# Cross-attention in transposed form in front of a mixture of experts

**Trace summary.** The page is one execution under the profiler, slowest core; times in us unless marked ns, Lnnn a source line. Parts: engine busy times, 40 slices in busy tenths (PEclk is TensorE's granted clock), DMA queues, the critical chain, the costliest instruction groups (busy, mean ns, idle before and its releaser), DMA issues.

```text
span 120.7 us, 1875 instructions
## 1 busy us (share of the span) xinstructions
PE 113.7 (94%) x490; PEld 76.8 (64%) x490; DVE 103.7 (86%) x248; ACT 53.6 (44%) x96; POOL 17.2 (14%) x34
## 2 busy tenths in 40 slices
PE   6998899999899799999999999999999999999990
PEld 2362377798787596666766766766757757667630
DVE  0699998849749998998999889999889999898991
ACT  4140494455171897967343235343244352244210
POOL 0319980000804500000000000000000000000300
PEclk9999999999859999999999999999999999999999
DMA  3688700000000001306984463144443154100202
GB/s 95 232 251 238 300 1 3 5 0 0 0 0 0 0 5 60 124 14 231 247 255 166 145 189 127 40 144 146 165 165 139 39 140 147 44 0 0 87 0 87
DMA packets 8598, 12.16 MB, mean 101 GB/s; under 512 B 1248, under 2 KB 4080, under 8 KB 8592
## 3 DMA queue, kind: packets, MB, share of 16 engines
q1 hardware_dynamic: 8304, 11.78, 30.6%
q10 hardware_dynamic: 288, 0.31, 0.8%
HBM read 11.50 MB, written 0.59 MB: 100 GB/s over the span
## 4 chain that ended last, share of the span: by engine, by line
PE 79%; DVE 12%; DMA 3%; issue 2%; POOL 1%; ACT 0%; DVEq 0%; POOLq 0%
PE bank L936 20%; PE bank L909 11%; PE bank L907 11%; PE bank L908 11%; PE bank L808 6%; PE bank L787 4%; PE bank L799 3%; DMA x_sb<-in_x 3%; PE bank L831 2%; DVE xl L371 2%; PE bank L900 2%; DVE sg L515 2%; PE bank L891 1%; POOL rstd L307 1%; PE bank L842 1%
## 5 line engine op out<-in xcount | busy, mean ns | idle before, releaser
L685 ACT ACTIVATE ge<-bank,b_sb 128x512 f32<-128x512 f32 x32 | 21.9, 686 | 37.6 <-PE bank L909 37.6
L907 PE MATMUL bank<-xh,w1h 128*128 128x512 f32 x64 | 37.0, 577 | 0.0
L936 PE MATMUL bank<-sg,w2s 128*128 128x512 f32 x62 | 31.8, 594 | 0.0
L492 DVE TENSOR_SCALAR bt<-bank,b1p 128x512 f32<-128x512 f32 x32 | 23.9, 749 | 4.2 <-PE bank L909 4.2
L909 PE MATMUL bank<-xh,w1l 128*128 128x512 f32 x64 | 25.2, 394 | 0.0
L908 PE MATMUL bank<-xlo,w1h 128*128 128x512 f32 x64 | 24.9, 389 | 0.0
L515 DVE SCALAR_TENSOR_TENSOR sg<-ge,pg 128x512 f32<-128x512 f32 x31 | 21.6, 698 | 0.3
L500 DVE SCALAR_TENSOR_TENSOR pg<-bt,gates 128x512 f32<-128x512 f32 x30 | 20.5, 684 | 0.0
L908 PEld LDWEIGHTS bank<-xlo,w1h 128*128 128x128 f32 x64 | 12.1, 189 | 8.2 <-issue 6.7
L907 PEld LDWEIGHTS bank<-xh,w1h 128*128 128x128 f32 x64 | 12.0, 188 | 8.1 <-DVE bt L492 6.3
L936 PEld LDWEIGHTS bank<-sg,w2s 128*128 128x128 f32 x62 | 11.4, 188 | 3.9 <-DVE sg L515 0.8
(11 more groups left out here) (102 smaller groups left out, 126.2 us busy)
## 6 DMA issues: line engine op xcount, KB each, us to landing
gates<-gate_rows SPq DMA_DIRECT2D x28, 256.0 KB, 3.4
w_sb<-in_w SPq DMA_DIRECT2D x4, 512.0 KB, 5.2
w2s<-in_w SPq DMA_DIRECT2D x16, 64.0 KB, 2.1
x_sb<-in_x SPq DMA_DIRECT2D x2, 256.0 KB, 3.4
out<-o_sb SPq DMA_DIRECT2D x1, 256.0 KB, 2.0
out<-o_sb SPq DMA_DIRECT2D x2, 128.0 KB, 1.8
cx<-in_ctx ACTq DMA_DIRECT2D x1, 160.0 KB, 3.3
pk<-in_first ACTq DMA_DIRECT2D x1, 138.5 KB, 3.9
```

The lines of the kernel that those rows point to most:

```text
L492: nc.vector.tensor_scalar(bt[j % NS][:], HB[j % 2][:], b1p[:, bass.ds(e, 1)], LIMIT + 1.0, ALU.add, ALU.min).then_inc(bt_made, 1)
L685: nc.scalar.activation(ge[j % NS][:], HA[j % 2][:], ACT.Gelu_apprx_sigmoid, bias=b1_sb[:, bass.ds(e, 1)]).then_inc(ge_made, 1)
L907: nc.tensor.matmul(dst[:], w1h[s][:, cols], xh[:, b], start=True, stop=False)
L936: nc.tensor.matmul(ACC[b][:], w2s[s][:], sg[j % NS][:], start=False, stop=last, skip_group_check=True).then_inc(down_done, 1)
```

**Old kernel.**

| what | value |
|---|---|
| time, median of 3 runs | 121.79 us (121.78 to 122.26) |
| the profiled execution: its time, its span | 122.27 us, 120.7 us |
| mean granted TensorE clock | 0.986 of full speed |
| busy: TensorE, VectorE, ScalarE, GpSimd | 113.7, 103.7, 53.6, 17.2 us |
| score products, L787: 16 records (two for each product) | 608 ns each on average |
| maximum L395, subtraction L400, 8 each | 684, 682 ns each |
| exponential L634, 8 | 634 ns each |
| copy of transposed probabilities L639, 8 | 588 ns each |

**Task.**

```python
def xattn(x, context, Wq, bq, Wk, bk, Wv, bv, Wo, bo):    # x: layernormed, (2, 512, 128)
    q = x @ Wq.T + bq                                      # context: (2, 32, 96)
    k = context @ Wk.T + bk
    v = context @ Wv.T + bv
    # 16 heads of 8 features
    attn = jnp.einsum('bihd,bjhd->bhij', q, k) * SCALE
    attn = jax.nn.softmax(attn, axis=-1)
    out = jnp.einsum('bhij,bjhd->bihd', attn, v).reshape(B, NQ, 128)
    return out @ Wo.T + bo
x = x + xattn(layernorm(x), ctx_768, ...)
x = x + ffn(layernorm(x), ...)    # RMS norm, top 4 of 16 experts, each: up, gate, down
```

**Change tried.** Scores are computed with (head, key) on the partitions and tokens along the row: four products for a batch, one for each group of four heads, each with 32 rows of the operands. The maximum is taken over each group of 32 partitions by a reduction with a block transpose, spread onto a diagonal (by GpSimd for even groups, by VectorE for odd ones), and subtracted by a product that accumulates onto the scores in PSUM. The exponential reads PSUM. Denominators and values are products with 32 output columns each, the denominators repeated over the eight features of a head. VectorE brings the denominators to the partitions by a block transpose, inverts them, transposes back and multiplies. The order of the instructions around it is changed on all engines.

```diff
         @block.gpsimd
...
+            def spread_maximum(n):
+                b, g = divmod(n, G)
+                pool.wait_ge(mx_made, n + 1)
+                nc.gpsimd.tensor_tensor(mxd[:, b, g].rearrange("p (n t) -> p n t", t=SQ),
+                                        mx[:, b, g].unsqueeze(2).to_broadcast([P, NB, SQ]),
+                                        par("token_mask").unsqueeze(1).to_broadcast([P, NB, SQ]),
+                                        ALU.mult).then_inc(mxd_pool, 1)
+            spread_maximum(0)
+            spread_maximum(2)
...
+            spread_maximum(4)
+            spread_maximum(6)
...
         @block.vector
...
             def maximum(n):
-                dve.wait_ge(scores_psum, n + 1)
-                nc.vector.tensor_reduce(mx[:, n // T, n % T], SC[n % T][:].rearrange("p (h k) -> p h k", h=H),
-                                        AX.X, ALU.max).then_inc(mx_made, 1)
-            def less_maximum(n):
+                b, g = divmod(n, G)
+                dve.wait_ge(scores_psum, b + 1)
+                nc.vector.tensor_reduce(mx[:, b, g], SC[g][:].rearrange("p (n t) -> p n t", t=SQ),
+                                        AX.X, ALU.max, apply_transpose=True).then_inc(mx_made, 1)
+            def spread_maximum(n):
...
+            def divide(b):
+                dve.wait_ge(den_psum, b + 1)
+                nc.vector.transpose(den[:, b], DEN[:]).then_inc(den_made, 1)
+                dve.wait_ge(den_made, b + 1)
+                nc.vector.reciprocal(rc[:, b], den[:, b].rearrange("p (n j d) -> p n j d", j=HG, d=HD)[:, :, :, 0]
+                                     ).then_inc(rc_made, 1)
+                dve.wait_ge(rc_made, b + 1)
+                nc.vector.transpose(rs[:, b].rearrange("p (n t) -> p n t", t=SQ),
+                                    rc[:, b].unsqueeze(3).to_broadcast([P, NB, HG, HD])).then_inc(rs_made, 1)
+                dve.wait_ge(rs_made, b + 1)
+                dve.wait_ge(ov_psum, b + 1)
+                nc.vector.tensor_tensor(oT[:, b], OV[:], rs[:, b], ALU.mult).then_inc(oT_made, 1)
...
             keys(0)
-            moments(2)
             value_blocks()
             keys(1)
+            moments(2)
             maximum(0)
+            maximum(1)
+            spread_maximum(1)
             normalise(2)
-            maximum(1)
-            less_maximum(0)
...
             maximum(2)
             maximum(3)
...
+            spread_maximum(3)
             maximum(4)
+            maximum(5)
+            spread_maximum(5)
             divide(0)
+            maximum(6)
+            maximum(7)
+            spread_maximum(7)
+            residual(0)
             divide(1)
...
         @block.scalar
...
             def exponential(n):
+                b, g = divmod(n, G)
+                act.wait_ge(shifted_psum, n + 1)
+                nc.scalar.activation(pr[:, b, g], SC[g][:], ACT.Exp, scale=SCALE).then_inc(pr_made, 1)
...
             project_out(2)
-            exponential(0)
-            exponential(1)
             query(2)
-            out_of_psum(0)
...
+            for n in range(B * G):
+                exponential(n)
             high_part(0)
...
         @block.tensor
...
+            def scores(b):
+                pe.wait_ge(kbd_made, b + 1)
+                pe.wait_ge(q_made, 2 + b)
                 if b:
+                    pe.wait_ge(pr_made, G)
+                for g in range(G):
+                    rows = slice(g * GD, (g + 1) * GD)
+                    last = nc.tensor.matmul(SC[g][:], KBD[rows, b].rearrange("p j k -> p (j k)"), qT[rows, b],
+                                            start=True, stop=False, skip_group_check=True)
+                last.then_inc(scores_psum, 1)
+            def shift(n):
...
+                nc.tensor.matmul(SC[g][:], LESS[:].rearrange("p j k -> p (j k)"), mxd[:, b, g], start=False, stop=True,
+                                 skip_group_check=True).then_inc(shifted_psum, 1)
+            def values(b):
+                pe.wait_ge(pr_made, G * (b + 1))
...
                 for g in range(G):
+                    last = nc.tensor.matmul(DEN[g * GD:(g + 1) * GD, :], KEYS[:].rearrange("p j d -> p (j d)"),
+                                            pr[:, b, g], start=True, stop=True)
+                last.then_inc(den_psum, 1)
                 for g in range(G):
+                    last = nc.tensor.matmul(OV[g * GD:(g + 1) * GD, :], VBD[:, b, g].rearrange("p j d -> p (j d)"),
+                                            pr[:, b, g], start=True, stop=True)
+                last.then_inc(ov_psum, 1)
...
             queries(1)
             scores(0)
+            shift(0)
+            project(2)
+            queries(2)
+            shift(1)
+            shift(2)
+            shift(3)
             scores(1)
...
             values(0)
+            shift(4)
+            shift(5)
+            combine(0)
+            shift(6)
+            shift(7)
             values(1)
...
-            pe.wait_ge(sd_made, B * T)
-            warm_up(1)
             transpose_xn(0)
             combine(1)
             logits(0)
-            pe.wait_ge(sd_made, B * T)
+            pe.wait_ge(pr_made, B * G)
             warm_up(2)
             odd_half(0, 0)
-            pe.wait_ge(sd_made, B * T)
             warm_up(1)
             even_half(0, 0)
```

More of the change, by code:

```diff
@@ L44 @@
 HG = H // G
-VW = HD + 1
+GD = HG * HD
+SQ = 32
+NB = N // SQ
 E = 16
@@ L61 @@
 _at = 0
-for _name, _n in (("ident", P), ("wqT", D), ("head_mask", H), ("group_mask", HG), ("bq", 1)):
+for _name, _n in (("ident", P), ("wqT", D), ("head_mask", HG), ("group_mask", HG), ("token_mask", SQ), ("bq", 1)):
     FIRST[_name] = (_at, _at + _n)
@@ L115, in build @@
         ctx4 = sb("ctx4", [C + 1, B, G, KV])
-        KBD = sb("KBD", [D, B, H, KV])
-        VBD = sb("VBD", [P, B, G, HG, VW])
+        KBD = sb("KBD", [D, B, HG, KV])
+        VBD = sb("VBD", [P, B, G, HG, HD])
+        KEYS = sb("KEYS", [P, HG, HD])
+        LESS = sb("LESS", [P, HG, KV], FP32R)
         xb = sb("xb", [P, B, T, D])
@@ L125, in build @@
         qT = sb("qT", [D, B, N])
[L126 to L131, removed]
+        mx = sb("mx", [P, B, G, NB])
+        mxd = sb("mxd", [P, B, G, N], FP32R)
+        pr = sb("pr", [P, B, G, N])
+        den = sb("den", [P, B, N])
+        rc = sb("rc", [P, B, NB, HG])
+        rs = sb("rs", [D, B, N])
         oT = sb("oT", [D, B, N])
@@ L182, in build @@
         bank = [st.enter_context(nc.psum_tensor(f"bank{i}", [P, N], FP32)) for i in range(8)]
-        XT, QW = bank[0], bank[1]
+        KVP = bank[6:8]
         SC = bank[2:6]
-        PT = bank[6:8]
+        DEN, OV = bank[0], bank[1]
+        WO = bank[6:8]
         XNT = [bank[2], bank[7]]
@@ L194, in build @@
         QUERY_STEPS = ((0, slice(0, N // 2), bank[0], bank[1]), (0, slice(N // 2, N), bank[4], bank[5]),
-                       (1, slice(0, N), bank[0], bank[1]))
+                       (1, slice(0, N), bank[6], bank[7]))
         HB = bank[2:4]
@@ L213, in build @@
         ctx4_made = sem("ctx4_made"); kv_psum = sem("kv_psum");
+        less_made = sem("less_made"); keys_made = sem("keys_made")
         kbd_made = sem("kbd_made"); vbd_made = sem("vbd_made"); xb_made = sem("xb_made")
@@ L217, in build @@
         xlT_made = sem("xlT_made"); q_psum = sem("q_psum"); q_made = sem("q_made")
-        scores_psum = sem("scores_psum"); mx_made = sem("mx_made"); sd_made = sem("sd_made")
-        pr_made = sem("pr_made"); pT_psum = sem("pT_psum"); pT_made = sem("pT_made"); pv_psum = sem("pv_psum")
-        rs_made = sem("rs_made"); on_made = sem("on_made"); oT_psum = sem("oT_psum"); oT_made = sem("oT_made")
+        scores_psum = sem("scores_psum"); mx_made = sem("mx_made")
+        mxd_dve = sem("mxd_dve"); mxd_pool = sem("mxd_pool"); shifted_psum = sem("shifted_psum")
+        pr_made = sem("pr_made"); den_psum = sem("den_psum"); ov_psum = sem("ov_psum")
+        den_made = sem("den_made"); rc_made = sem("rc_made"); rs_made = sem("rs_made"); oT_made = sem("oT_made")
         wo_psum = sem("wo_psum"); x1_made = sem("x1_made"); stats2_made = sem("stats2_made")
@@ L308, in _ @@
                                         ALU.pow).then_inc(rstd_made, 1)
+                if i == 1:
+                    pool.wait_ge(pk_in, 16)
+                    nc.gpsimd.tensor_scalar(LESS[:], par("group_mask").unsqueeze(2).to_broadcast([P, HG, KV]), -1.0,
+                                            None, ALU.mult).then_inc(less_made, 1)
+            def spread_maximum(n):
[7 more added lines that the diff above has]
+            spread_maximum(2)
             pool.wait_ge(rows_in, 32)
@@ L320, in _, with split_first @@
                                     ALU.subtract).then_inc(wgl_made, 1)
-            pool.wait_ge(w1_in[0], 16)
-            for s in range(Q):
+            pool.wait_ge(b1_in, 16)
+            nc.gpsimd.tensor_scalar(b1p[:], b1_sb[:, E:2 * E], 1.0, None, ALU.add).then_inc(b1p_made, 1)
+            spread_maximum(4)
```

(166 more changed lines are left out.)

**Outcome.** The edit cost 5.6% of the run time.

| what | before | after |
|---|---|---|
| time, median | 122.03 us (121.78 to 122.27) | 128.86 us (128.43 to 129.51) |
| ratio, 95% interval | | 1.0561 [1.0536, 1.0586] |
| the profiled execution: its time, its span | 122.27 us, 120.7 us | 128.82 us, 127.3 us |
| mean granted TensorE clock | 0.986 | 0.905 |
| busy: TensorE, VectorE, ScalarE, GpSimd | 113.7, 103.7, 53.6, 17.2 us | 111.6, 102.9, 47.9, 22.8 us |

The kernel is 6.8 us slower. TensorE, VectorE and ScalarE each have less busy time, and GpSimd has 5.6 us more. Executions of one and the same kernel differ in the granted clock and then by 2 to 3 us, so each ratio here is taken from the faster executions of both kernels, and where a trace is of another execution its time is given.

What follows compares the result with a forecast made beforehand. TensorE was taken to set the time, followed up to the first xn tile at 31.92 us. The sum was 121.8 - 0.5 (shorter chain) + 1.9 (clock, some 3 us weighed at two thirds) = 123.2 us, range 119.8 to 126.8.

Steps and rivals of the forecast that it cites:

- 0.5 less for a shorter chain: Chain up to the first xn: it begins at 31.4 us instead of 31.92, half a microsecond earlier.
- 1.9 more for the clock: Scores, denominators and output products double if the clock falls: some 3 us, weighed at two thirds.
- everything behind xn was taken as unchanged: Behind the first xn tile, at 31.92 us before the change: nothing changes, so no term.
- Four tiles were taken to share the array: TensorE's products: four tiles take about one 512-column product, 0.94 us; one after another, each group costs 2.8 us more.
- 64 value products taken away: TensorE's work: the change removes 64 value products, besides the probability and output transposes.
- The sum at a held clock: Chain from batch 1's xl (13.7 us) through query (17), exponentials (19.5), second scores (20.5) and first division (26.2) to xn (31.4).
- a spread: VectorE's chain: a spread or a maximum takes about 0.6 us each.
- a division: VectorE's chain behind the second scores: the first division takes 2.1 us and ends at 26.2.
- The four exponentials: ScalarE, queued behind batch 1's query: four at 0.63 us, ending at 19.5; the second scores wait for all.
- The clock's price: TensorE idling through exponentials and VectorE's chain: at a fallen clock scores, denominators and output products double, some 3 us.
- the 17 of the forecast: The clock may fall from about 17 us on, where batch 1's transposes, copy, query product and bias end.
- The strongest way to the other side: Rival: the clock holds and spreads don't collide with GpSimd, giving 120.6 us; faster overall had chance 0.36.

Runs made afterwards that it cites:

- all three edits: Changed kernel with batch 1's query ahead of the maxima, dummy products in TensorE's gaps and GpSimd's splits moved away from xn: ratio to before 0.9970 [0.9935, 1.0005].

**Why the prediction was wrong.**

The forecast was slower by 1.2 us, 123.2 within 119.8 to 126.8 us. The direction was right; the measured 128.86 us lies over the range.

The main cause of the loss is that batch 1's query was put behind VectorE's first maxima and spread, which left TensorE in gaps in which its granted clock fell to half. With only that query put ahead again, attention's end (the first tile of xn, the second normalisation) came at 31.89 us, against 36.27 in the changed kernel and 31.92 in the one before, and the kernel took 122.62 us in one run and 124.5 to 124.75 in three others, against 128.4 to 129.5. Order and clock overlap: dummy products in the gaps, without any reordering, brought the first xn to 33.19 us, so the clock costs at least 3.1 us ahead of it; at the held clock the reordering brought 2.1 us more, to 31.13. With reordering, dummy products and the moved splits of GpSimd together the kernel took 0.9970 [0.9935, 1.0005] of the time before. What the transposed form is worth by itself these runs don't separate, since that kernel holds 35 dummy products too.

The forecast let the time grow by 1.4 us from 121.8: 0.5 less for a shorter chain, 1.9 more for the clock. In the traces the span grew by 6.6: 1.3 for the chain up to xn at a held clock, 3.1 for the clock and 2.2 behind xn. Three steps failed, in the same order by 1.8, 1.2 and 2.2 us. The largest is the last: everything behind xn was taken as unchanged.

Step by step:

- The forecast followed TensorE's in-order work up to the first xn, and that held up as the point to follow. It then said that everything behind it is unchanged, and gave it no term; of the 6.6 us by which the span grew, 4.35 stand ahead of xn and 2.2 behind it. Nearly all of the 2.2 us are the clock, which stayed at half through the router's products (0.20 to 0.23 us each against 0.11) and the first expert products (0.43 against 0.23): from the router's first product to the end of the second part of the second expert product the chain took 5.25 us instead of 2.96. Ahead of that, GpSimd's splits of the first expert weights, which had been done early, now ran beside xn. It took 1.68 us instead of 1.10, and 1.11 with the splits moved away and nothing else altered, which brought the first expert product forward by 0.4 us; against the kernel before, the chain from the first xn to the router's first product is 0.3 us longer (3.81 against 3.55). The Trainium skill, "SBUF — State Buffer", section "Who interferes with whom", states that a VectorE `tensor_scalar` can enter a two-port mode and that the engine of the two that starts second then waits for the whole of the other's instruction. The trace agrees as far as it goes: one of the four xn tiles takes 0.88 us instead of 0.34 and ends 0.08 us behind the GpSimd subtraction beside it. By the records this tile began 0.08 us ahead of that subtraction, so the order of start isn't shown.
- Four tiles were taken to share the array in about the time of one product, 0.94 us. Four score products took 1.18 us and the denominators 1.11 at full clock: right in kind. The Trainium skill, "TensorE: Matmul & The Clock Gate", Part 3, has 3.07 times for four row tiles; 4 x 0.94 / 1.18 gives 3.2 here. The forecast's count of 64 value products taken away is one of records; the products are 32, which changes nothing in the sum.
- The sum at a held clock said 31.4 us for the first xn, 0.5 us ahead of the kernel before. The kernel with the gaps filled measured 33.19, 1.3 us behind it. The order that proved the main cause was in this sum, but at 0.7 us (batch 1's normalised tokens, xl, at 13.7 instead of 13.0 us); xl ended at 14.43. The mis-sized terms are VectorE's: a spread (a maximum put onto its diagonal) took 1.04 us, not 0.6, and the sum has three of them; a division took 2.7 us, not 2.1, with 0.55 us for the reciprocal. Each VectorE spread ends 0.5 us behind the GpSimd spread that began 0.5 us ahead of it, as if it had waited for that one. This is read from the order in the timeline and was not tried; a spread that takes 1.04 us by itself would look the same. The four exponentials were cheaper than forecast, 1.96 us instead of 2.5.
- The clock's price was put at 3 us and measured at 3.1 or somewhat more ahead of xn, so its mechanism and size were right. The failing step was to weigh it at two thirds (1.9 us) against a held clock. The first fall came at about 14.4 us, earlier than the 17 of the forecast, behind a gap of 2.06 us that stood in the sum itself, since the first product that subtracts a maximum had to wait for the first spread.
- The forecast had its direction from the clock alone: at a held clock it saw a gain of 0.5 us at xn, where the runs show a loss of 1.3. The strongest way to the other side was 120.6 us with a held clock and spreads that don't collide with GpSimd's. The spreads took 1.04 us in every kernel traced, so no run shows that condition met; with clock, order and splits mended runs came down to 121.2 us.

**What to carry to other kernels.**

Taking work off the engine that sets the pace brought nothing here, because something else then ordered that engine's list: look first at which long-latency chain (here the second batch's query) the new lists put behind what. The cut in TensorE's work opened gaps, and the price of the half clock (3.1 us ahead of xn, and more behind it) belonged in the sum as the likely case, through to the next dense stage. Moving work onto an idle engine needs a look at what runs beside it there: beside xn the splits lengthened it from 1.11 to between 1.67 and 2.34 us, and moved ahead, beside VectorE's maxima and spreads, they left these at 1.30 us a pair and 1.04 us (there a GpSimd cast took 0.86 instead of 0.40 us, off the chain).

**What the runs showed of the hardware.**

- A maximum with a block transpose costs no more than the plain one: 691 ns against 684 ns for 128x512 from PSUM. A block transpose of 128x512 took 0.70 to 0.72 us from PSUM.
- The time of one kernel on one core goes with the granted clock: with GpSimd's splits moved ahead, and nothing else altered, it took 124.96 us at a mean clock of 0.956 and 128.12 us at 0.89. With all three edits and dummy products up to the router's products as well, eight runs took 121.22 to 121.64 us.
